# Recurrence of a two-layer block: weights as 128x32 stationary blocks with two moving state columns

**Profiler page.** How to read it: one execution, slowest core, us unless ns; L and a number is a source line. 1 busy time by engine, 2 the same in 40 slices (tenths; PEclk the granted TensorE clock), 3 DMA queues, 4 the chain that set the end, 5 groups by cost and what they waited for, 6 DMA issues and landing times.

```text
span 1483.7 us, 77699 instructions
## 1 busy us (share of the span) xinstructions
PE 1261.1 (85%) x33491; PEld 854.3 (58%) x33491; DVE 641.5 (43%) x2405; ACT 676.7 (46%) x2178; POOL 392.1 (26%) x1345
## 2 busy tenths in 40 slices
PE   2778698999989797989898888989898989988987
PEld 0444366666656565656565666656565656663533
DVE  3688702335443434444444343434334434534332
ACT  0455464545444454545455544545454444542211
POOL 2544203323222222313232322232222222323200
PEclk9898888999999898989999998989898989999999
DMA  8000000000000000000000000000000000000000
GB/s 231 1 0 0 1 6 3 10 4 15 4 15 4 14 5 9 9 9 10 9 9 9 9 9 9 9 10 5 13 5 13 4 15 4 15 4 13 5 8 6
DMA packets 15881, 19.78 MB, mean 13 GB/s; under 512 B 3538, under 2 KB 14930, under 8 KB 15571
## 3 DMA queue, kind: packets, MB, share of 16 engines
q1 hardware_dynamic: 13680, 12.07, 3.0%
q10 hardware_dynamic: 1890, 2.79, 0.7%
HBM read 10.66 MB, written 2.10 MB: 9 GB/s over the span
## 4 chain that ended last, share of the span: by engine, by line
PE 58%; DVE 16%; issue 12%; ACT 9%; POOL 3%; DMA 1%; DVEq 0%; SPq 0%; ACTq 0%
PE bank L1224 21%; PE bank L1152 8%; PE bank L1139 6%; PE bank L1185 6%; DVE bank L1016 5%; PE bank L1201 5%; PE bank L1085 4%; ACT hist L723 3%; ACT xp_buf L642 3%; PE bank L1073 3%; PE bank L1173 2%; POOL scal L387 2%; PE bank L1213 1%; DMA xp_buf<-in_x_dram 1%; DVE nw L832 1%
## 5 line engine op out<-in xcount | busy, mean ns | idle before, releaser
L1016 DVE STREAM_TRANSPOSE bank<-bank 128x64 f32<-128x64 f32 x1024 | 271.5, 265 | 680.6 <-PE bank L1224 676.3
L1224 PE MATMUL bank<-wh,hist 128*16 128x64 f32 x16384 | 442.0, 225 | 108.7 <-issue 47.5
L723 ACT ACTIVATE hist<-bank 128x4 f32<-128x4 f32 x1024 | 178.7, 174 | 641.4 <-DVE bank L1016 634.5
L1224 PEld LDWEIGHTS bank<-wh,hist 128*16 128x16 f32 x16384 | 258.8, 97 | 290.5 <-ACT hist L723 186.4
L642 ACT ACTIVATE xp_buf<-bank 128x512 f32<-128x512 f32 x512 | 303.8, 597 | 17.5 <-PE bank L1139 15.7
L1152 PE MATMUL bank<-xp_buf,vals 128*17 128x64 f32 x8192 | 252.0, 232 | 18.0 <-issue 17.7
L1139 PE MATMUL bank<-qT,kT 96*128 96x64 bf16 x4096 | 211.4, 196 | 20.4 <-ACT xp_buf L642 14.2
L1139 PEld LDWEIGHTS bank<-qT,kT 96*128 96x128 bf16 x4096 | 159.0, 99 | 70.1 <-ACT xp_buf L642 38.1
L1085 PE MATMUL bank<-ident_bf 128*128 128x128 bf16 (+3 forms) x705 | 179.0, 308 | 2.7 <-DVE mod L795 2.5
L1152 PEld LDWEIGHTS bank<-xp_buf,vals 128*17 128x17 f32 x8192 | 150.5, 102 | 50.4 <-issue 26.0
L420 POOL TENSOR_TENSOR scal<-scal,tiny 128x1 f32<-128x1 f32 x80 | 15.3, 192 | 490.6 <-ACT work L663 185.5
(11 more groups left out here) (195 smaller groups left out, 1204.2 us busy)
## 6 DMA issues: line engine op xcount, KB each, us to landing
xp_buf<-in_x_dram SPq DMA_DIRECT2D x4, 512.0 KB, 14.7
wf<-in_L_cond_w_f_dram SPq DMA_DIRECT2D x2, 1024.0 KB, 13.4
work<-in_x_dram SPq DMA_DIRECT2D x32, 64.0 KB, 2.5
work<-work SPq DMA_DIRECT2D x16, 128.0 KB, 2.0
out_dram<-work SPq DMA_DIRECT2D x64, 32.0 KB, 1.5
qf<-in_L_cond_w_ada_dram ACTq DMA_DIRECT2D x2, 768.0 KB
bf<-in_L_cond_b_f_dram ACTq DMA_DIRECT2D x1, 512.0 KB, 13.2
work<-in_L_cond_w_q_dram SPq DMA_DIRECT2D x1, 256.0 KB, 17.1
```

Source lines behind the costliest of these rows:

```text
L723: a.activation(hist[:, :, ROWS * (t + 1):ROWS * (t + 1) + B], z[:, 64:128].rearrange("p (c r) -> p c r", c=2)[:, :, B * m:B * m + B], ACT. ...
L1016: v.transpose(z[:, 64:128], z[:, 0:64]).then_inc(s["tr_v"], 1)
L1224: mm = t_.matmul(z[32 * j:32 * j + ROWS, 0:64], hist[:, c, base:base + ROWS], wh[:, c, 64 * j:64 * j + 64], start=False, stop=(c == 1 and ...
```

**Old kernel.**

| what | value |
|---|---|
| median of 3 runs | 1487.44 us (1483.8 to 1487.51) |
| profiled execution, span | 1483.7 us |
| TensorE matmul (PE) busy | 1261.1 us, 85%, 33491 instructions |
| TensorE weight load (PEld) busy | 854.3 us, 58% |
| VectorE (DVE) busy | 641.5 us, 43% |
| ScalarE (ACT) busy | 676.7 us, 46% |
| mean granted TensorE clock | 0.942 of full |

**Task.**

```python
x = x + _L0_cond_ref(x, cond[:, None, :], ...)     # attention, feed-forward, layer norms
xW = jnp.einsum('ntd,dh->nth', x, Wx) + b          # x: (2, 1024, 256), Wx: (256, 256)
def step(prev_h, xw_t):                            # prev_h: (2, 256), Wh: (256, 256)
    next_h = jnp.tanh(xw_t + prev_h @ Wh)
    return (next_h, next_h)
_, hs = jax.lax.scan(step, cond, jnp.swapaxes(xW, 0, 1))
x = x + jnp.swapaxes(hs, 0, 1)
```

**Patch.** The state product takes the weights as stationary operand, in sixteen blocks of 128 x 32 (two chunks of rows, two of columns, four column groups), and moves the two state columns of the step. The result comes out with the state's index on the partitions, so no transpose follows. The input product and the bias of a whole tile are put into the bank once a tile. The filling is narrower and in column groups. The history of states is dense, and its former second use as scratch space in the preparation goes to a new tensor. Loops over tiles are written out straight on all engines.

```diff
 def walk(eng, slot):
-    for n in range(-3, LOOP[0]):
-        for t in range(TOK):
-            slot(n, t)
-    with eng.Fori(*LOOP) as n:
-        for t in range(TOK):
-            slot(n, t)
-    for n in range(LOOP[1], TILES + 1):
+    for n in range(-3, TILES + 1):
         for t in range(TOK):
             slot(n, t)
...
     if ahead >= TILES - 1:
-        return [3, 3]
+        return [2]
     if ahead == TILES - 2:
-        return [3, 3] if fixed < 3 else [1]
-    return [2] if load < 2.5 else [1] if fixed < 1 else []
+        return [2] if fixed < 3 else [1]
+    return [1] if load < 2.5 else []
...
-        hist = sb("hist", [P, 2, (TOK + 1) * ROWS])
+        hist = sb("hist", [P, DC, TOK + 1, B])
+        side = sb("side", [P, 8 * D])
...
+        def z_of(n):
+            return z_bank[n % 2][:, 0:DC * TOK * B].rearrange("p (c t b) -> p c t b", c=DC, b=B)
...
             def rnn_step(n, t):
-                m = t % BLK
-                z = z_bank[(t // BLK) % 2]
-                act.wait_ge(s["tr_v"], n * TOK + t + 1)
-                a.activation(hist[:, :, ROWS * (t + 1):ROWS * (t + 1) + B],
-                             z[:, 64:128].rearrange("p (c r) -> p c r", c=2)[:, :, B * m:B * m + B],
-                             ACT.Tanh).then_inc(s["h_a"], 1)
+                act.wait_ge(s["z_pe_step"], n * TOK + t + 1)
+                a.activation(hist[:, :, t + 1, :], z_of(n)[:, :, t, :], ACT.Tanh).then_inc(s["h_a"], 1)
...
-            def rnn_step(n, t):
-                z = z_bank[(t // BLK) % 2]
-                dve.wait_ge(s["z_pe_step"], n * TOK + t + 1)
-                v.transpose(z[:, 64:128], z[:, 0:64]).then_inc(s["tr_v"], 1)
...
-            def inputs(k, part):
-                z = z_bank[k % 2]
-                for j in range(QUAD):
-                    dst, cols = z[32 * j:32 * j + ROWS, 0:64], slice(64 * j, 64 * j + 64)
-                    t_.matmul(dst, xT[:, part, ROWS * k:ROWS * (k + 1)], wx[:, part, cols], start=False, stop=False,
-                              skip_group_check=True)
+            def inputs(n, m):
+                for c in range(DC):
+                    t_.matmul(z_of(n)[:, m, :, :].rearrange("p t b -> p (t b)"), wx[:, c, P * m:P * m + P], xT[:, c, :],
+                              start=False, stop=False, skip_group_check=True)
...
             def rnn_step(n, t):
-                m = t % BLK
-                z = z_bank[(t // BLK) % 2]
-                base = ROWS * (t if t else TOK) - B * m
                 pe.wait_ge(s["h_a"], n * TOK + t + 1)
-                for c in range(2):
-                    for j in range(QUAD):
-                        mm = t_.matmul(z[32 * j:32 * j + ROWS, 0:64], hist[:, c, base:base + ROWS],
-                                       wh[:, c, 64 * j:64 * j + 64], start=False, stop=(c == 1 and m == BLK - 1),
-                                       skip_group_check=True)
+                for c in range(DC):
+                    for m in range(DC):
+                        for j in range(QUAD):
+                            o = P * m + 32 * j
+                            mm = t_.matmul(z[32 * j:32 * j + 32, m, t, :], wh[:, c, o:o + 32],
+                                           hist[:, c, t if t else TOK, :], start=False, stop=(c == DC - 1),
+                                           skip_group_check=True)
                 mm.then_inc(s["z_pe_step"], 1)
-            def keep_clock(t, n):
-                fill(z_bank[(t // BLK + 1) % 2], 1, 1 + n, False)
+            def keep_clock(n, width):
+                for j in range(QUAD):
+                    t_.matmul(z_bank[(n + 1) % 2][32 * j:32 * j + 32, 2 * P:(2 + width) * P]
+                              .rearrange("p (a n) -> p a n", a=width), ident_bf[:, 32 * j:32 * j + 32],
+                              ident_bf[:].rearrange("p (a n) -> p a n", a=1).broadcast_to([P, width, P]),
+                              start=False, stop=False, skip_group_check=True)
```

More of the change, by code:

```diff
@@ L35 @@
 QUAD = 4
-BLK = 8
-ROWS = B * BLK
 HALF = TOK // 2
 LEAD = 12
-LOOP = (1, TILES - 3)
 PREP_FILL = 14
@@ L52, in pairs @@
 def pairs(eng, step):
[L54 to L58, removed]
+    for m in range(PAIRS):
+        step(m, min(2, PAIRS - 1 - m))
 def live(tile):
@@ L104 @@
 F2, Y2, GATE2, MOB2_TANH, XO, XO_TURN = 50, 58, 60, 63, 68, 71
-BIAS = 1
-INPUTS = 2
-FIRST_INPUTS = 61
+INPUTS = 61
 FLUSH = (49, 5)
@@ L122, in fixed_costs @@
             cost[(LEAD + at + c) % TOK] += 1.3
-        cost[(LEAD + FIRST_INPUTS + c) % TOK] += 1
-        for k in range(TOK // BLK - 1):
-            cost[(LEAD + BLK * k + INPUTS + c) % TOK] += 1
+        cost[(LEAD + INPUTS + c) % TOK] += 2
     return cost
@@ L208, in build @@
         wx = sb("wx", [P, DC, D])
-        wh = sb("wh", [P, 2, D])
-        bh = sb("bh", [P, D // QUAD])
+        wh = sb("wh", [P, DC, D])
+        bh = sb("bh", [P, DC])
         mod = sb("mod", [P, 6 * D])
@@ L245, in build @@
         bns = y[:, 0, 0:6 * TILES].rearrange("p (i n) -> p i n", n=6)
[L246 to L250, removed]
+        ysq = (ysq0, side[:, 0:3 * D])
+        kf = (kf0, side[:, 3 * D:4 * D])
+        rest = (resid, side[:, 4 * D:5 * D])
+        stack = (stackb, side[:, 5 * D:8 * D].bitcast(BF16).rearrange("p (h a d) -> p h a d", h=H, a=PARTS))
         oT, y1, y1T, junk_a, xin, wa, wb, junk_v, x1, xo, aT, oat, wc, xhold = carve(
@@ L282, in build @@
             y2_v y2s_a c4_g w2_v w22_a w2x_v tm_g tm_a mob2_g xo_v xo_pe xT_a xin_in x_held
-            bias_v bits_pe z_pe_step tr_v h_a flush_pe out_v out_dma""".split()
+            bias_v bits_pe z_pe_step h_a flush_pe out_v out_dma""".split()
         s = {n: sem(n) for n in names}
@@ L330, in _ @@
                              w.rearrange("(c p) n -> p c n", p=P)).then_inc(s["w_in"], 16)
-            for dst, w in ((wo, w_o), (wf1, w_f1), (wf2, w_f2), (wx, w_x)):
+            for dst, w in ((wo, w_o), (wf1, w_f1), (wf2, w_f2), (wx, w_x), (wh, w_h)):
                 sp.dma_start(dst[:], w.rearrange("(c p) n -> p c n", p=P)).then_inc(s["w_in"], 16)
-            whv = w_h.rearrange("(j c p) n -> j p c n", c=2, p=32)
-            for j in range(QUAD):
-                sp.dma_start(wh[32 * j:32 * j + 32, :, :], whv[j]).then_inc(s["w_in"], 16)
-            sp.wait_ge(s["gmem"], 2)
-            hv = cond.rearrange("b (j c p) -> j c p b", c=2, p=32)
-            for j in range(QUAD):
-                for c in range(2):
-                    sp.dma_start(hist[32 * j:32 * j + 32, c, ROWS * TOK:ROWS * TOK + B], hv[j, c],
-                                 allow_slow_non_contiguous=True).then_inc(s["h0_in"], 16)
+            for c in range(DC):
+                sp.dma_start(hist[:, c, TOK, :], cond[:, c * P:(c + 1) * P].rearrange("b p -> p b"),
+                             allow_slow_non_contiguous=True).then_inc(s["h0_in"], 16)
             def slot(n, t):
@@ L466, in _ @@
             restart()
-            pool.wait_ge(s["kev_v"], TILES)
-            g.memset(hist[:], 0.0).then_inc(s["gmem"], 1)
             def mobius(n_tanh, ss_w, dot, ss_x, p_out, q_out, tm_g, tm_a, i1):
@@ L553, in _ @@
                 act.dma_start(dst[:], rows_of(bvec).broadcast_to([P, n])).then_inc(s["b_in"], 16)
-            for j in range(QUAD):
-                act.dma_start(bh[32 * j:32 * j + 32, :], rows_of(b_h[64 * j:64 * j + 64]).broadcast_to([32, 64]))\
-                    .then_inc(s["b_in"], 16)
+            act.dma_start(bh[:], b_h.rearrange("(c p) -> p c", p=P), allow_slow_non_contiguous=True)\
+                .then_inc(s["b_in"], 16)
             act.wait_ge(s["st_v"], 2)
@@ L718, in rnn_step @@
             def rnn_step(n, t):
-                m = t % BLK
-                z = z_bank[(t // BLK) % 2]
-                act.wait_ge(s["tr_v"], n * TOK + t + 1)
-                a.activation(hist[:, :, ROWS * (t + 1):ROWS * (t + 1) + B],
-                             z[:, 64:128].rearrange("p (c r) -> p c r", c=2)[:, :, B * m:B * m + B],
-                             ACT.Tanh).then_inc(s["h_a"], 1)
+                act.wait_ge(s["z_pe_step"], n * TOK + t + 1)
+                a.activation(hist[:, :, t + 1, :], z_of(n)[:, :, t, :], ACT.Tanh).then_inc(s["h_a"], 1)
             def slot(n, t):
                 if isinstance(n, int) and (n, t) == (-1, TOK - 1):
-                    act.wait_ge(s["h0_in"], 16 * 2 * QUAD)
+                    act.wait_ge(s["h0_in"], 16 * DC)
                     act.nop().then_inc(s["h_a"], 1)
@@ L873, in prepare @@
                 restart()
-            dve.wait_ge(s["b_in"], 16 * 10)
+            dve.wait_ge(s["b_in"], 16 * 7)
             scaled(0, 0)
@@ L1026, in store, with bias @@
                 ins.then_inc(s["out_v"], 1)
[L1028 to L1034, removed]
-            def slot(n, t):
[L1037 to L1042, removed]
+            def bias(n):
+                dve.wait_ge(s["bits_pe"], 2)
+                if n >= 1:
+                    dve.wait_ge(s["z_pe_step"], n * TOK - TOK + INPUTS)
```

(64 more changed lines are left out.)

**Predicted.** The step's chain was taken to bound the tail, TensorE's throughput nearly as hard the middle: 25 us saved in the tail, 70 lost in the middle, 47 of restarts and perhaps 50 gained, about 50 saved: 1430 us, range 1340 to 1610.

**Outcome.** Slower: a run takes 22.7% more time than it did.

The kernel with the change took 1825.22 us (1820.45 to 1829.68, four runs) against 1486.43 us before: 1.227 times as long, 95% interval 1.2232 to 1.2309. The forecast was 1430 us.

What follows compares the result with a forecast made beforehand.

Steps and rivals of the forecast that it cites:

- The sum of TensorE's time in the middle: Middle steps: products hold TensorE 0.21 us more, inputs return 0.08 and filling 0.05; some 0.08 x 890 = 70 us lost.
- the forecast's 0.21: Middle steps: TensorE held 0.21 us more per step by the products, 32 instructions in place of 16.
- the forecast's 0.08: Middle steps: TensorE's net extra time per step, 0.08 us, after what input products and filling give back.
- The spacing and the chain: Each step: 32 instructions near 13 ns apart take about 0.57 us, and the chain through products and tanh 0.82.
- the strongest rival: State product: 32-column loads about 23 ns apart, products 0.88 us, chain 1.13, time near 1640 us; slower given 0.36.
- the 25 us that the tail was to save: Last 130 steps, where little else runs: the shorter chain saves about 0.19 us each, 25 us.
- The loops: Loop restarts, taken as most of the 47.5 us issue idle at the state product; removing them was counted as 47 us.
- The forecast's 1.21 us for a step of the middle: Middle of the kernel before: step length from the profile, (869.8 - 800.6) / 57 = 1.21 us.

**Why the prediction was wrong.**

The prediction said 1430 us; the changed kernel took 1825.22 against 1486.43 before. The main cause is the doubled number of TensorE instructions a step, 32 matmuls with 32 loads in place of 16 and 16: with the clock nearly given back (32 columns moving in place of two, clock 0.903) the kernel still took 1634.72 us, 252 more than the kernel before with nothing but its loops written out straight (1382.92). The second cause is the clock, about half with the two moving columns, worth the other 190 us. The straight loops were a gain of 102 us that hid part of both.

- **The sum of TensorE's time in the middle failed.** It said that 16 instructions more hold TensorE for 0.21 us a step, of which 0.13 come back from the input product and the filling, so that the middle loses 0.08 x 890 = 70 us. Between 300 and 1100 us the kernel before with straight loops makes 742 steps of 1.08 us, the changed kernel 509 of 1.57. The views by windows of these 800 us have for each, in this order, all of TensorE's work and the state product alone:

```profile
300.00:1100.00 800.00, 756.35 (x23642) 537.17 (x23635) 365.57 (x1498) 420.27 (x1486) 227.83 (x870) 1.00 0.04 10
300.00:1100.00 800.00, 310.75 (x11893) 180.50 (x11886) 1.00 0.04 10
...
300.00:1100.00 800.00, 765.07 (x23775) 622.37 (x23772) 133.75 (x468) 286.41 (x1021) 155.26 (x594) 0.52 0.03 8
300.00:1100.00 800.00, 320.20 (x16303) 295.97 (x16300) 0.52 0.03 8
```

  TensorE's work grew from 1.02 to 1.50 us a step, by 0.48 in place of 0.08, and fills 96% of the time. The state product grew by 0.21 (0.42 to 0.63), all the rest by 0.27, though the change had made the rest smaller: at half clock it takes longer. That the product's part is the forecast's 0.21 is luck: at full clock the 32 instructions took 0.43 us and the 16 of before 0.42. With half of the state product left out, so that a step has 16 pairs of load and matmul again, the changed kernel took 1429.90 us, 395 us less; with 32 columns moving the same edit took 1634.72 to 1284.58, 350 less.

- **The sum had no term for the arrival of the instructions.** It priced an instruction by its spacing in a burst, and missed that the stream has a rate of its own. With 32 columns moving, TensorE's work was 1.08 us a step (630.26 of 800 us, 582 steps), 0.06 more than in the kernel before with straight loops, near the forecast's 0.08; but the step took 1.37, and 182 of 900 us were waits for instructions. TensorE's program came in packets of 256 instructions (381 packets for 97,648 instructions); the long pauses stood multiples of 128 loads and 128 matmuls apart, and at most 137 packets arrived in any 500 us, one in about 3.7 us. The kernel before with straight loops took 117 and had less than 2 us of such waits in 900. Sixteen tiny products a step, added to it in 54 of 64 steps and waited for by nobody, took it from 1382.92 to 1624.34 us, and gaps of up to 1.6 us appeared. The Trainium skill, "Runtime: NRT & Kernel Launch", section "Instruction fetch mechanics", has the blocks of 256 instructions, and calls the cost of crossing a border mostly hidden. The traces agree with the block and not with the rest: the 182 us of 900, at a clock of 0.903, were such waits. The measurement decides.

- **The clock was left out of the sum.** It took the durations of the full clock for granted, and no rival in it had the clock fall. In the 80 us before the recurrence began at 278 us the granted clock was between 0.88 and 1.00, but for one stretch of 10 us at 0.52; from 290 us on it was 0.50, with short spells at 1.00, and between 300 and 1100 us 0.52 where the kernel before had 0.95. Moving 32 columns instead, with the same blocks, instructions and filling, raised the mean from 0.581 to 0.903 and took the time from 1825.22 to 1634.72 us. Putting the old amounts of filling back did not (0.593, 1920.21 us). Two moving columns do not settle the level by themselves: with half of the product left out the clock was 0.64 between 300 and 1100 us, at both levels in turn. The Trainium skill, "TensorE: Matmul & The Clock Gate", section "What's actually happening", says that the clock follows how busy the engine has been, and has two levels, 1.2 and 2.4 GHz; the levels agree. Busy time as the trace counts it does not tell which one is granted: matmuls filled 96.04 of 100 us at 0.52.

- **The spacing and the chain were about right, but bought nothing.** The forecast was 0.57 us for a step's 32 instructions and 0.82 for the chain. At full clock the instructions took 0.43 us, about 8 ns apart, not the 23 that the strongest rival took from the store's loads; at half clock 0.60. An undisturbed step of the tail took 0.90 us at half clock against 1.01 before. Yet the last 61 steps took 1.05 us each against 1.02, and the 25 us that the tail was to save did not come. A tail step with its filling is 72 instructions, so a block lasts for 256 / 72 = 3.6 steps, and then the loads wait; with 2,239 matmuls and as many loads in 65 us the tail runs at 69 instructions a us, as the middle does with 32 columns moving (68). In the middle the chain no longer decides.

- **The loops were undersized.** The forecast counted 47 us of restarts, the idle at the state product's line alone. Straight loops took the kernel before to 1382.92 us, 0.9301 times (0.9271 to 0.9330), about 102 us: waits of up to 4.7 us at the loads vanished, on two lines, and the clock in the middle went from 0.95 to 1.00. The forecast's 1.21 us for a step of the middle had one such restart in it, at 813.90 us; with straight loops the step is 1.08. The Trainium skill, "Runtime: NRT & Kernel Launch", section "Instruction fetch mechanics", says that a taken branch out of the fetched blocks stalls until its target is fetched; this run agrees with it.

How the 442 us between 1382.92 and 1825.22 divide depends on the order: the columns are worth 190 us with 32 pairs and 145 with 16, the pairs 395 and 350. In the changed kernel itself only 37 us of TensorE's idle from 300 to 1200 us are waits for instructions. Its 93 instructions a step (2 x 23,775 / 509) would take about 1.34 us at 70 a us, an estimate from the fastest arrival, and its work at half clock takes 1.50: so there the work comes last, in the tail and with 32 columns the arrival. With two columns the halved product was already faster than the kernel before (1429.90 against 1486.43 us), though slower than that kernel with straight loops. The halved product also leaves out the own time of 16 pairs; that time and the wait for blocks were not parted in that run. The tiny products part them only by a bound: 16 of them at 8 to 10 ns could cost 140 us, and 241 were measured, some of it by the clock, 0.92 in place of 0.98. Why blocks come no faster was not tried; the transfer of one took only about 1.1 us (1.9% of 16 engines' 500 us, over 133 packets).

**What to carry to other kernels.**

Count the instructions of an engine's stream as well as their time: a form of a product that is cheaper for each step but takes twice the instructions can end at the rate at which the program arrives (about 70 instructions a us here), and long issue gaps at equal counts of instructions are its mark. A shorter chain is no gain where its steps need more instructions than arrive. Read the granted clock before any duration of TensorE, and when products are made narrow, price the sum at both levels. When a change has several parts, measure the harmless one alone: here the straight loops, by themselves, were the gain.

**What the runs showed of the hardware that was not expected.**

In four column groups, 32 loads of 128 x 32 (fp32) and their matmuls of two columns started about 8 ns apart at full clock ((0.43 - 0.18) / 31, with a single matmul of 0.164 to 0.215 us) and 13 at half. TensorE's program never arrived faster than 137 packets of 256 instructions in 500 us, 70 instructions a us. More moving columns cost little: 32 in place of 2 took a step's products from 0.43 to between 0.46 and 0.48 us at full clock, and an undisturbed step of the tail was 0.76 us, though with the waits for instructions the last 33 steps took 1.06 us each. Waits for instructions and a lower clock were seen together: the kernel before with straight loops stood at 1.00 between 300 and 1100 us, and with the tiny products and their gaps at 0.91. Which brought the other was not tried.
